# The causal mask for the row maxima: from a TensorE matmul to a fused VectorE add-and-max

**Profiler page.** The page is one execution under the profiler, slowest core; times in us unless marked ns, Lnnn a source line. Parts: engine busy times, 40 slices in busy tenths (PEclk is TensorE's granted clock), DMA queues, the critical chain, the costliest instruction groups (busy, mean ns, idle before and its releaser), DMA issues.

```text
span 682.0 us, 13092 instructions
## 1 busy us (share of the span) xinstructions
PE 606.1 (89%) x4396; PEld 409.4 (60%) x4396; DVE 480.7 (70%) x1031; ACT 371.1 (54%) x647; POOL 297.6 (44%) x295
## 2 busy tenths in 40 slices
PE   5089889999999899989999899989999898897495
PEld 3026446656765577557775576556765574566475
DVE  3186767976788769975797768976797767655545
ACT  4305656675477635674477635675377534672150
POOL 5712426432472437542471437443472326245402
PEclk9658989999999999998999999999999998999679
DMA  8552543531345221630335220730324221000000
GB/s 256 152 95 47 132 72 78 117 60 29 52 128 86 48 43 38 159 64 13 61 121 81 46 46 32 163 60 12 76 58 69 48 48 62 33 1 16 16 1 32
DMA packets 38991, 46.92 MB, mean 69 GB/s; under 512 B 11168, under 2 KB 22304, under 8 KB 38944
## 3 DMA queue, kind: packets, MB, share of 16 engines
q1 hardware_dynamic: 38944, 46.31, 32.2%
HBM read 16.65 MB, written 4.19 MB: 31 GB/s over the span
## 4 chain that ended last, share of the span: by engine, by line
PE 66%; DVE 14%; SPq 10%; issue 4%; ACT 3%; POOL 1%; DMA 1%; DVEq 0%; POOLq 0%; ACTq 0%
PE scratch L861 35%; PE o_ps L928 9%; PE scores_T L911 8%; PE scores L883 7%; SPq L415 7%; DVE hid_lo L772 4%; PE scratch L935 3%; PE scores L893 3%; DVE maxima L719 2%; DVE x_T_lo L772 1%; DVE stat L736 1%; DVE y L819 1%; ACT x_T_hi L658 1%; SPq L442 1%; SPq L439 1%
## 5 line engine op out<-in xcount | busy, mean ns | idle before, releaser
L619 ACT ACTIVATE probs<-scores_T 128x512 f32<-128x512 f32 x320 | 185.8, 596 | 150.1 <-PE scores_T L911 149.2
L883 PE MATMUL scores<-qk_stack 96*128 96x384 bf16 (+3 forms) x512 | 127.2, 314 | 41.1 <-DMA qk_stack<-qk_part 18.3
L504 POOL TENSOR_SCALAR_AFFINE_SELECT probs<-probs 128x512 f32<-128x512 f32 x128 | 83.4, 662 | 165.3 <-ACT probs L619 164.9
L911 PE MATMUL scores_T<-qk_stack 98*128 98x384 bf16 (+3 forms) x512 | 123.7, 305 | 3.9 <-DMA qk_stack<-shift 3.0
L713 DVE TENSOR_REDUCE maxima<-scores 128x1 f32<-128x512 f32 x128 | 84.9, 681 | 30.7 <-PE scores L893 30.0
L520 POOL TENSOR_TENSOR rstd<-ve,minus_half 128x1 f32<-128x1 f32 (+1 forms) x48 | 29.7, 620 | 154.2 <-DVE ve L745 129.0
L772 DVE TENSOR_TENSOR hid_lo<-whole,hid_hi 128x512 fp32r<-128x512 f32 x64 | 68.7, 1082 | 38.0 <-ACT hid_hi L658 38.0
L883 PEld LDWEIGHTS scores<-qk_stack 96*128 96x128 bf16 x512 | 43.6, 99 | 78.6 <-DVE maxima L719 22.9
L928 PE MATMUL o_ps<-probs,v_aug 128*32 128x512 f32 (+3 forms) x1024 | 90.3, 449 | 0.1
L893 PE MATMUL scores<-mask,ident_b 128*128 128x256 bf16 (+1 forms) x320 | 83.7, 262 | 0.0
L911 PEld LDWEIGHTS scores_T<-qk_stack 98*128 98x128 bf16 x512 | 41.2, 98 | 68.2 <-issue 32.4
(11 more groups left out here) (126 smaller groups left out, 1185.7 us busy)
## 6 DMA issues: line engine op xcount, KB each, us to landing
qk_stack<-qk_part SPq DMA_DIRECT2D x384, 64.0 KB, 2.4
c_in<-in_ctx_T_dram SPq DMA_DIRECT2D x8, 512.0 KB, 4.9
x_in<-in_x_T_dram SPq DMA_DIRECT2D x8, 512.0 KB, 3.9
out_dram<-z SPq DMA_DIRECT2D x16, 256.0 KB, 3.0
y<-in_x_dram SPq DMA_DIRECT2D x7, 512.0 KB, 3.6
probs<-in_L_xattn_W_dram SPq DMA_DIRECT2D x1, 1024.0 KB, 8.6
v_aug<-in_L_xattn_W_dram SPq DMA_DIRECT2D x1, 1024.0 KB, 10.9
qk_stack<-shift SPq DMA_DIRECT2D x64, 4.0 KB, 1.7
```

Of the source, the lines that this page charges most:

```text
L504: nc.gpsimd.affine_select(out=part, in_=part, compare_op=ALU.is_gt, fill=0.0, base=0, pattern=[[0, GH], [1, P]], channel_multiplier=-1).th ...
L619: nc.scalar.activation(dst, bank, ACT.Exp, scale=SCALE).then_inc(exp_done, 1)
L883: nc.tensor.matmul(bank[:, at:at + w], q_stack[0:STACK, g, h, P * qt:P * qt + P], k_stack[0:STACK, g, h, 0:w], start=(at == 0), stop=False)
L911: last = nc.tensor.matmul(bank[:, at:at + S - P * kt], k_stack[0:SHIFTED, r, h, P * kt:P * kt + P], q_stack[0:SHIFTED, r, h, P * kt:S], st ...
```

**Timings so far.**

| what | value |
|---|---|
| median of 3 runs | 685.82 us (682.01 to 687.1) |
| the profiled execution itself, its span | 682.0 us |
| TensorE matmul busy | 606.1 us (89%), 4396 matmuls |
| VectorE busy | 480.7 us (70%), 1031 instructions |
| ScalarE busy | 371.1 us (54%) |
| GpSimd busy | 297.6 us (44%) |
| 130 to 200 us: matmuls, matmul busy, VectorE busy | 503, 66.74 us, 53.74 us of 70 |
| 340 to 410 us: matmuls, matmul busy, VectorE busy | 504, 66.69 us, 54.01 us of 70 |
| maxima of 384 columns (x128), of 128 columns (x128) | 549 ns, 278 ns each |

**Computes.**

```python
q = (query @ Wq + bq).reshape(b, s, N_HEADS, D_K).transpose(0, 2, 1, 3)
k = (key @ Wk + bk).reshape(b, s, N_HEADS, D_K).transpose(0, 2, 1, 3)
v = (values @ Wv + bv).reshape(b, s, N_HEADS, D_K).transpose(0, 2, 1, 3)
scores = jnp.einsum('bhqd,bhkd->bhqk', q, k) / jnp.sqrt(jnp.float32(D_K))
allowed = j < i + mask                      # mask is 0
scores = jnp.where(allowed, scores, NEG_INF)
attn = jax.nn.softmax(scores, axis=-1)
attn = attn.at[:, :, 0, :].set(0.0)
ctx = jnp.einsum('bhqk,bhkd->bhqd', attn, v)
ctx = ctx.transpose(0, 2, 1, 3).reshape(b, s, d)
x = layer_norm(query + ctx @ Wo + bo, ln1_g, ln1_b)
out = layer_norm(x + relu(x @ W1 + b1) @ W2 + b2, ln2_g, ln2_b)
```

**Modification.** The mask is now a VectorE operand. A wide mask (`mask_row`: zeros, then the diagonal block at the end) lies in SBUF; one `tensor_tensor_reduce` for each tile adds it to the scores in PSUM, writes the sum back in place and gives the row maximum. The 320 mask matmuls and the bf16 identity are gone. The two heads of slots 8 and 9, which shared one reduction, now have one instruction each. The loop is replaced by written-out iterations.

```diff
-LOOP_FROM, LOOP_TO = 3, BATCHES - 2
-HEAD = range(-1, LOOP_FROM)
-TAIL = range(LOOP_TO, BATCHES + 2)
...
-        ident_b = sb("ident_b", [P, P], bf16)
-
-        mask = sb("mask", [P, 3, P], bf16)
+
+        mask = sb("mask", [P, QT + 1, P], bf16)
+        mask_row = mask[:, 0:QT, :].rearrange("p a n -> p (a n)")
...
         def iterations(eng, iteration):
-            for rep in HEAD:
-                iteration(rep, rep)
-            with eng.Fori(LOOP_FROM, LOOP_TO) as it:
-                iteration(it, LOOP_FROM)
-            for rep in TAIL:
+            for rep in range(-1, BATCHES + 2):
                 iteration(rep, rep)
...
                 if s < 4:
-                    last = nc.vector.reduce_max(top[:, s, 3:4], bank, AX.X)
+                    tiles = [(s, 3, 0)]
                 elif s < 8:
-                    nc.vector.reduce_max(top[:, s - 4, 2:3], bank[:, 0:384], AX.X)
-                    last = nc.vector.reduce_max(top[:, s - 4, 0:1], bank[:, 384:512], AX.X)
+                    tiles = [(s - 4, 2, 0), (s - 4, 0, 384)]
                 else:
-                    h = 2 * (s - 8)
-                    last = nc.vector.reduce_max(top[:, h:h + 2, 1], bank.rearrange("p (h n) -> p h n", h=2), AX.X)
+                    tiles = [(2 * (s - 8), 1, 0), (2 * (s - 8) + 1, 1, 256)]
+                for h, qt, at in tiles:
+                    w = P * (qt + 1)
+                    earlier = mask[:, QT, :] if qt == 0 else mask_row[:, S - w:S]
+                    last = nc.vector.tensor_tensor_reduce(bank[:, at:at + w], bank[:, at:at + w], earlier, 1.0,
+                                                          LOWEST, ALU.add, ALU.max, top[:, h, qt:qt + 1])
                 last.then_inc(nat_read, 1)
...
                 for h, qt, at in tiles:
                     w = P * (qt + 1)
-                    nc.tensor.matmul(bank[:, at:at + w], q_stack[0:STACK, g, h, P * qt:P * qt + P],
-                                     k_stack[0:STACK, g, h, 0:w], start=(at == 0), stop=False)
-
-
-                if s < 4:
-                    diagonal, added = bank[:, 384:512], mask[:, 0, :]
-                elif s < 8:
-                    diagonal, added = bank[:, 256:512], mask[:, 1:3, :].rearrange("p a n -> p (a n)")
-                else:
-                    diagonal, added = bank.rearrange("p (h n) -> p h n", h=2)[:, :, P:2 * P], mask[:, 0:2, :]
-                last = nc.tensor.matmul(diagonal, ident_b[:], added, start=False, stop=True)
+                    last = nc.tensor.matmul(bank[:, at:at + w], q_stack[0:STACK, g, h, P * qt:P * qt + P],
+                                            k_stack[0:STACK, g, h, 0:w], start=True, stop=True)
                 last.then_inc(nat_full, 1)
```

More of the change, by code:

```diff
@@ L30 @@
 MASKED = -1e30
+LOWEST = -3e38
 TINY = 1e-30
@@ L350, in bass_xattn @@
         z_scaled, z_ready = sem("z_scaled"), sem("z_ready")
-        CONSTS = 8
+        CONSTS = 6
         pool_passed, dve_passed, sp_passed = sem("pool_passed"), sem("dve_passed"), sem("sp_passed")
         def after(eng, semaphore, count):
-            if not isinstance(count, int) or count > 0:
+            if count > 0:
                 eng.wait_ge(semaphore, count)
@@ L365, in use @@
             bank, count = uses_before(rep, r, name)
-            per_iteration = len(scratch_order(rep)[bank::BANKS])
-            return bank, (count if isinstance(it, int) else it * per_iteration + (count - per_iteration * rep))
+            return bank, count
         def wait_full(eng, it, rep, r, name):
@@ L483, in _ @@
             nc.gpsimd.memset(ident[:], 0.0).then_inc(consts_built, 1)
-            nc.gpsimd.memset(ident_b[:], 0.0).then_inc(consts_built, 1)
             nc.gpsimd.memset(mask[:], 0.0).then_inc(consts_built, 1)
             nc.gpsimd.memset(minus_half[:], -0.5).then_inc(consts_built, 1)
[L487 to L494, removed]
+            pool.wait_ge(consts_built, 3)
+            nc.gpsimd.affine_select(out=ident[:], in_=ident[:], compare_op=ALU.not_equal, fill=1.0, base=0,
+                                    pattern=[[-1, P]], channel_multiplier=1).then_inc(consts_built, 1)
+            nc.gpsimd.affine_select(out=mask[:, QT - 1:QT + 1, :], in_=mask[:, QT - 1:QT + 1, :],
+                                    compare_op=ALU.is_gt, fill=MASKED, base=0,
+                                    pattern=[[0, 2], [-1, P]], channel_multiplier=1).then_inc(consts_built, 1)
+            pool.wait_ge(consts_built, 5)
+            nc.gpsimd.affine_select(out=mask[:, QT, :], in_=mask[:, QT, :], compare_op=ALU.is_gt, fill=0.0, base=0,
                                     pattern=[[0, P]], channel_multiplier=1).then_inc(consts_built, 1)
-            pool.wait_ge(consts_built, 8)
+            pool.wait_ge(consts_built, 6)
             def keep_earlier(n, i):
@@ L844, in _ @@
             split_weights(1)
+            dve.wait_ge(consts_built, CONSTS)
             dve.wait_ge(x_hi, 1)
@@ L1009, in _ @@
             for _ in range(WARM_UP):
-                nc.tensor.matmul(scratch[:, 0, 0:3 * P], ident_b[:], mask[:].rearrange("p a n -> p (a n)"),
-                                 start=True, stop=True)
+                nc.tensor.matmul(scratch[:, 0, 0:3 * P], mask[:, 0, :], mask_row[:, 0:3 * P], start=True, stop=True)
             iterations(pe, iteration)
```

**After the run.** Change in run time: +0.42%.

The changed kernel took 688.45 us (median of 9 runs, 686.79 to 690.37) beside 685.73 us before; the ratio is 1.0042 with a 95% interval of 1.0023 to 1.0062. It is 0.4% slower. The profiled execution has a span of 687.2 us.

A forecast was written before the change was run, and what follows sets the result against it. The prediction took TensorE to bound the middle of the kernel, with short stretches where VectorE's queue is last. Its sum was 685.8 - 23 (mask matmuls) + 8 (VectorE's added work and waits), about 671 us, range 650 to 706 us.

The forecast's parts named there:

- The price of the work taken from TensorE: Middle of the kernel: removing 320 mask matmuls takes 20 to 25 us off TensorE's path, 23 in the sum.
- The mask matmuls cost TensorE about 29 us: On the chain, 128 mask matmuls at 0.06 us and 192 at 0.11 us come to about 29 us.
- The chain's 3% (20 us): Share of the span that the chain of waits holds in mask matmuls: 3%, 20 us.
- VectorE would be busy for 490 to 515 us: VectorE takes over the masking; its busy time over the whole kernel would be 490 to 515 us.
- 2 to 7 us of the added time would reach the end: About a fifth of VectorE's busy time lies on the path, so 2 to 7 us is lost.
- some 5 us more for the fuller queue: Fixed order of steps makes TensorE wait for VectorE's fuller queue: perhaps 5 us lost.
- about 8 in the sum: The sum's added cost, +8 us, for VectorE's added work and TensorE's waits for its fuller queue.
- stream nearly like an addition: Fused add-and-max at an addition's pace, 683 ns for 512 columns: only the split pair costs more, 10 us.
- the 22 us: On VectorE, producing the maximum and writing back add some 50 ns to each of 448 instructions: 22 us.
- Writing out the loop gives nothing: Middle loop: no gain, since written-out and looped stretches start matmuls at the same rate, 503 and 504 in 70 us.
- The way to be slower: Fused instruction at 1082 ns for 512 columns: VectorE fills 620 us and bounds, about 730 us; slower by over 1%: 0.21.

**Why the prediction was wrong.**

The prediction said 671 us, 15 us faster; the kernel took 688.45 us, 0.4% slower than before. Two steps of it failed, and both turn on waits of TensorE that other engines end. The longest of these comes once in each iteration: TensorE stalls until VectorE, which is late there, has taken a pair of row maxima from the bank.

- The price of the work taken from TensorE. The prediction took 23 us off the time for the 320 mask matmuls; their removal is worth 11.0 us. This is the larger part of the miss.
- TensorE's clock, for which the sum had no term. The change made the stall longer, from 2.48 to 3.09 us, and behind it the clock fell to 1.2 GHz in all six middle iterations of the profiled execution; in the kernel before it had fallen in one of the six. With idle matmuls put into the stall (their results go to a bank that is about to be overwritten; the stall ended where it did without them), the changed kernel took 676.79 us: the falls of the clock cost it 11.7 us. Idle matmuls at the same place of the kernel before, with its loop written out, gave back 3.7 us. The change thus added 8.0 us of slow clock.

The clock is the main cause of the kernel's coming out slower: with the stall filled in both, the change is a gain of 6.2 us (683.04 to 676.79 us). It is not the profiled executions alone that show it. The granted clock of a whole execution was 0.941 to 0.952 in 19 runs of the kernel before, 0.924 to 0.933 in all 9 of the changed kernel, and 0.945 to 0.952 in the 4 of the changed kernel with the stall filled.

Point by point:

- *The mask matmuls cost TensorE about 29 us, and 20 to 25 us of it would leave the path.* This term was mis-sized. With the stall filled in both kernels, so that the clock held, taking only the mask matmuls out moved the time from 683.04 to 672.08 us, 11.0 us. The chain's 3% (20 us) was at most an upper bound: a piece on the chain, taken away, lets the next chain through. Between these two kernels TensorE's busy time fell by 22.4 us, and its idle time rose by 12.5. Its waits for row maxima went from 11.0 to 16.7 us with VectorE's work unchanged, and those for the transfers that fill `qk_stack`, the operands of the score matmuls, from 21.7 to 26.9 us.
- *VectorE would be busy for 490 to 515 us, and 2 to 7 us of the added time would reach the end, with some 5 us more for the fuller queue.* Right in the busy time (501.4 us), and near in the cost: 4.7 us with the clock held, against about 8 in the sum. That 4.7 us is the least certain term. It is a difference between two kernels of four runs each, on two chips; by their ratios to the kernel before, 0.9873 and 0.9815, it is some 4 us, and the intervals of these ratios reach 0.5% and 0.2% to either side. The fused instruction did stream nearly like an addition from PSUM and SBUF (701 ns for 512 columns); the count behind the 22 us was 448 where the kernel has 512, and the extra cost is a second instruction of 139 ns for each tile that fetches the maximum and mostly hides under the next start.
- *Writing out the loop gives nothing.* Right: alone it took 686.73 us, ratio 1.0019 (0.9992 to 1.0045).
- *The way to be slower: the fused instruction at the pace of the slow two-operand rows, 1082 ns for 512 columns, 730 us.* It didn't happen, and the 1082 ns was no pace: it is the mean of 64 subtractions whose median is 692 ns and whose slowest, the held-up ones, take up to 2857. The kernel was slower in a way that the prediction didn't name.

The terms as measured: 685.7 us before, plus 1.0 for the loop written out (not to be told from nothing), less 11.0 for the mask matmuls, plus 4.7 for VectorE, plus 8.0 for the clock makes 688.4. Each term is a difference of two measured times, so the sum closes by itself and proves none of them; it shows where the miss lies. Against the forecast's -23, +8 and nothing for the clock, the misses are 12.0, -3.3 and 8.0 us.

Both failed steps come from one thing that the prediction did not ask: who ends the waits that follow the work taken away. At the longest of them others set the end: GpSimd scales `y`, VectorE's two subtractions take 5.1 us beside it, and the maxima follow. Less work ahead of the wait only makes it begin sooner (2.91 us with the mask matmuls out alone), and slower maxima make it end later (2.66 us with the fused instructions alone); 2.48 + 0.43 + 0.18 is the 3.09 us of both. That the hold-up itself comes from GpSimd was read from the timeline and not tested. The Trainium skill, page "SBUF — State Buffer", section "SBUF: two separate sides", says that VectorE and GpSimd share a pair of ports as an exclusive lock, which an instruction of VectorE with two SBUF inputs needs against a GpSimd instruction that reads SBUF. The trace agrees: the two subtractions with both inputs in SBUF take 5.06 us beside the scalings, against a median of 0.69 us each, while no fused instruction, whose scores lie in PSUM, takes more than 0.73 us.

**What to carry to other kernels.**

Before pricing work that is taken from TensorE, look at the waits behind it: if another engine sets their end, the work turns into idle time, and a longer idle time can cost the clock of the stretch that follows (here 8.0 us, more than the 6.2 us that the change gains with the clock held). Read the granted clock and the count of matmuls by window beside the busy share, which stays near 100% while the engine runs at half speed. To test whether the clock is the cause, put matmuls that write to a bank about to be overwritten into the stall, see that the wait ends no sooner, and do the same in the kernel before: what they give back there and not in the control is what the change costs through the clock.

**What the runs showed of the hardware.**

The same place of six like iterations gave stalls of equal length and yet not the same clock. In one profiled execution of each kernel, stalls of 2.48 us were followed by half clock in one iteration of six, 2.66 us in four, 2.91 us in five and 3.09 us in all six, these last alternating between a short and a longer slow stretch. An iteration with the short one took 76.2 us and with the longer one some 77.5 us, against 74.7 us with the clock held. The Trainium skill, page "TensorE: Matmul & The Clock Gate", section "What's actually happening", says that a hardware monitor sets the clock by how busy TensorE has been and runs free of the kernel: "it doesn't reset when your kernel starts". These counts agree with it: the same stall is caught in one iteration and missed in another. How often it is caught rose with the stall's length in these four kernels; whether the length of the iteration matters too was not tested.

The fused add-and-max is two instructions in the trace, 512 of each. Putting them in place of the reductions, with the mask matmuls kept, raised VectorE's busy time by 21 us and the time of the kernel by 8.1 us, falls of the clock in four iterations included.
